# A Mamba-and-mixture-of-experts block: the second batch's head moved one step sooner

### What does this kernel compute?

```python
xn = layernorm(x)                                   # x: (2, 512, 256)
# the scan, 16 states for each of 256 channels
x_dbl = xn @ W_xproj.T                              # 64 + 16 + 16 columns
delta = softplus(x_dbl[..., :64] @ W_dt.T + b_dt)
dA = exp(delta[..., None] * A);  BX = delta[..., None] * B * xn[..., None]
h[t] = dA[t] * h[t-1] + BX[t];   y = sum over states of h * C, plus D * xn
# the experts: 8 of width 176, top 2 of a softmax router, and a shared one of 704
C = top-2 routing weights (tokens x 8)
moe = sum over e of C[:, e] * ((silu(xn @ Wg[e]) * (xn @ Wu[e])) @ Wd[e])
shared = sigmoid(xn @ Wsg) * ((silu(xn @ Sg) * (xn @ Su)) @ Sd)
out = x + y + moe + shared
```

### What was edited?

For batch 1, `turn_x`, `project_x`, `turn_small`, the router, the gates, z, `save_rows`, softplus and the transfers `add_x` and `add_delta` stand one step sooner; `make_u` stands two steps sooner. The second pair of banks serves k = 1 only, and no longer k = 3. ScalarE's `gates(1)` stands ahead of the first exponential (`decay`) of its step. VectorE makes the hidden product for k = 11 and 12, where it did for 12 and 13.

```diff
--- before.py
+++ after.py
@@ -77,7 +77,7 @@
-HERE = (3, 12, 13, 16, 20, 24, 28)
+HERE = (3, 11, 12, 16, 20, 24, 28)
 
 
 def hidden_by(k):
@@ -228,7 +228,7 @@
         Z = (ACC, ACC + 2)
 
         def banks(k):
-            return (ACC + 2, ACC + 3) if k in (1, 3) else (G, U)
+            return (ACC + 2, ACC + 3) if k == 1 else (G, U)
 
         def gate_rows(k):
             return ps[:, banks(k)[0], :] if whole(k) else ps[0:HALF, U, :]
@@ -335,7 +335,7 @@
                 for m in range(WS, CHUNKS):
                     if max(last_k(m - WS) + 1, first_k(m) - 5) == k:
                         load_w(m)
-                if k == 8:
+                if k == 7:
                     save_rows(1)
                 if k == 9:
                     for b in range(NB):
@@ -428,18 +428,18 @@
             drive_first()
             hidden(0)
             for k in range(1, NF - 1):
-                if k == 7:
+                if k == 6:
                     replicate(1)
                 if k >= LEAD:
                     drive(k - LEAD + 1)
                 for m in range(3, CHUNKS):
                     if (m == k + 2 if m < WS else k == first_k(m) - 2):
                         low_w(m)
-                if k == 5:
+                if k == 4:
                     add_x()
-                if k == 10:
+                if k == 9:
                     add_delta()
-                if k == 13:
+                if k == 11:
                     make_u()
                 if k - LEAD in SKIP:
                     add_skip(SKIP.index(k - LEAD))
@@ -592,10 +592,11 @@
                 tanh(k)
                 if k == 1:
                     normalise(TB, NT)
+                if k == 6:
+                    gates(1)
                 if LEAD <= k < NF - 1:
                     decay(k - LEAD + 1, 0)
-                if k == 7:
-                    gates(1)
+                if k == 6:
                     take_z(0)
                 if LEAD <= k < NF - 1:
                     decay(k - LEAD + 1, 1)
@@ -606,19 +607,19 @@
                     high_w(k + 3)
                 if k in SKIP:
                     skip(SKIP.index(k))
-                if k == 4:
+                if k == 3:
                     turned_x(1)
                     high_x(1)
                     negate_x()
+                if k == 4:
+                    copy_proj()
                 if k == 5:
-                    copy_proj()
+                    router_exp(1)
                 if k == 6:
-                    router_exp(1)
+                    take_z(1)
                 if k == 7:
-                    take_z(1)
+                    soft_exp_both()
                 if k == 8:
-                    soft_exp_both()
-                if k == 9:
                     soft_log_both()
                     act.preload_act_table_set("exp_and_others")
             act.wait_ge(y_final, 2 * NB)
@@ -810,7 +811,7 @@
                         weigh_h(k - LEAD, kc)
                 weigh_up(k)
                 silu(k)
-                if k == 6:
+                if k == 5:
                     logits(1)
                     choose(1)
             hidden_last(NF - 1)
@@ -821,8 +822,8 @@
         def _(pe):
             def turn_x(b):
                 if b:
-                    pe.wait_ge(q_ready, 4)
-                    pe.wait_ge(ag_ready, 4)
+                    pe.wait_ge(q_ready, 2)
+                    pe.wait_ge(ag_ready, 2)
                 for j in range(TB):
                     if b:
                         pe.wait_ge(xn_act, j + 3)
@@ -881,11 +882,9 @@
                 else:
                     pe.wait_ge(xl_ready, KC)
                 pe.wait_ge(wl_ready, m + 1)
-                if k in (2, 3):
-                    pe.wait_ge(q_ready, k - 1)
-                elif k == 4:
-                    pe.wait_ge(q_ready, 3)
-                elif k > 4:
+                if k == 2:
+                    pe.wait_ge(q_ready, 1)
+                elif k > 2:
                     pe.wait_ge(q_ready, k)
                     if not whole(k - 1):
                         pe.wait_ge(ag_ready, k)
@@ -893,11 +892,9 @@
 
             def gated(k):
                 m, b = FFN[k]
-                if k in (2, 3):
-                    pe.wait_ge(ag_ready, k - 1)
-                elif k == 4:
-                    pe.wait_ge(ag_ready, 3)
-                elif k > 4:
+                if k == 2:
+                    pe.wait_ge(ag_ready, 1)
+                elif k > 2:
                     pe.wait_ge(ag_ready, k)
                 project(m, b, banks(k)[0], 0).then_inc(g_done, 1)
 
@@ -964,19 +961,19 @@
             up(1)
             turn_gates(0)
             gated(1)
-            for k in range(2, 5):
+            for k in range(2, 4):
                 up(k)
                 gated(k)
                 down(k - 2)
             turn_x(1)
-            down(3)
-            for k in range(5, NF):
+            down(2)
+            for k in range(4, NF):
                 up(k)
                 if whole(k):
                     gated(k)
+                if k == 5:
+                    turn_small(1)
                 if k == 6:
-                    turn_small(1)
-                if k == 7:
                     turn_gates(1)
                     full_rank(1, 0)
                 if k == NF - 1:
```

### Where does the old version spend its time?

The page is one execution under the profiler, slowest core; times in us unless marked ns, Lnnn a source line. Parts: engine busy times, 40 slices in busy tenths (PEclk is TensorE's granted clock), DMA queues, the critical chain, the costliest instruction groups (busy, mean ns, idle before and its releaser), DMA issues. The chain is left out here.

```text
span 192.4 us, 2718 instructions
## 1 busy us (share of the span) xinstructions
PE 183.2 (95%) x826; PEld 141.8 (74%) x826; DVE 177.4 (92%) x270; ACT 94.8 (49%) x156; POOL 156.2 (81%) x113
## 2 busy tenths in 40 slices
PE   7889999999999999998999999999998999999992
PEld 2337788876768788876787788877876888768781
DVE  1889999998889999899999999999999998999992
ACT  2499995491376694344353723444434344342310
POOL 1054899999969997999998999889999989797500
PEclk9999999999999999999999999999999999999997
DMA  5925953989988999999799989899999946593006
GB/s 176 336 108 97 372 196 91 201 219 207 224 184 197 230 244 247 290 239 208 180 284 291 251 233 216 202 227 216 280 270 249 282 151 175 129 228 73 0 1 219
DMA packets 18617, 39.53 MB, mean 205 GB/s; under 512 B 2217, under 2 KB 4586, under 8 KB 18602
## 3 DMA queue, kind: packets, MB, share of 16 engines
q1 hardware_dynamic: 14202, 25.73, 43.2%
q0 software_dynamic: 3856, 13.11, 35.5%
q10 hardware_dynamic: 544, 0.52, 0.8%
HBM read 24.80 MB, written 1.18 MB: 135 GB/s over the span
## 5 line engine op out<-in xcount | busy, mean ns | idle before, releaser
L373 POOL TENSOR_TENSOR bx<-u,bb 128x1024 f32<-128x1024 f32 x31 | 79.5, 2563 | 0.0
L718 DVE TENSOR_TENSOR_SCAN ps<-ps,bx 128x512 f32<-128x512 f32 x64 | 74.9, 1216 | 1.0 <-POOL bx L373 1.0
L922 PE MATMUL ps<-w_r,hid 128*128 128x256 f32 (+1 forms) x272 | 64.7, 380 | 0.5 <-POOL hid L387 0.3
L922 PEld LDWEIGHTS ps<-w_r,hid 128*128 128x128 f32 (+1 forms) x272 | 50.9, 189 | 10.3 <-issue 2.7
L873 PE MATMUL ps<-xh,wg_h 128*128 128x512 f32 x132 | 56.3, 426 | 2.2 <-DVE qs L745 2.0
L562 ACT ACTIVATE th<-ps 128x512 f32<-128x512 f32 (+1 forms) x34 | 20.3, 596 | 72.5 <-PE ps L873 72.4
L873 PE MATMUL ps<-xl,wg_h 128*128 128x512 f32 x132 | 52.1, 395 | 0.0
L873 PE MATMUL ps<-xh,wg_l 128*128 128x512 f32 x132 | 52.1, 395 | 0.0
L552 ACT ACTIVATE ps<-delta,A 128x512 f32<-128x512 f32 x64 | 41.7, 685 | 7.4 <-DVE hc L729 7.4
L387 POOL TENSOR_TENSOR hid<-ag,qs 128x512 f32<-128x512 f32 (+1 forms) x26 | 37.1, 1426 | 6.0 <-DVE ag L756 5.0
L729 DVE TENSOR_TENSOR hc<-ps,cc 128x512 f32<-128x512 f32 x64 | 40.6, 678 | 0.0
(11 more groups left out here) (79 smaller groups left out, 95.7 us busy)
## 6 DMA issues: line engine op xcount, KB each, us to landing
hc<-hc POOLq DMA_DIRECT2D x21, 512.0 KB, 7.8
bb<-rows SPq DMA_DIRECT2D x32, 256.0 KB, 5.6
cc<-rows SPq DMA_DIRECT2D x32, 256.0 KB, 4.6
w_r<-w SPq DMA_DIRECT2D x17, 384.0 KB, 6.5
hc<-soft POOLq DMA_DIRECT2D x2, 512.0 KB, 5.8
out<-xt SPq DMA_DIRECT2D x3, 256.0 KB, 2.2
xt<-x SPq DMA_DIRECT2D x1, 512.0 KB, 5.4
xl<-xnT POOLq DMA_DIRECT2D x1, 512.0 KB, 6.8
```

The lines of the kernel that those rows point to most:

```text
L373: pool.tensor_tensor(bx[:, s % 2, :, :], u[:, :, tokens(b)], bs[:, None, :].to_broadcast([P, KC, L]), ALU.mult).then_inc(bx_ready, KC)
L718: dve.tensor_tensor_scan(ps[:, DA + kc, :], ps[:, DA + kc, :], bx[:, s % 2, kc, :], 0.0, ALU.mult, ALU.add).then_inc(scanned, 1)
L922: last = pe.matmul(acc(b)[:, j, :], units(hid, k)[:, j * P:(j + 1) * P], w_r[0:rows_used, m % WS, 2 * KC * P:], start=first and j % 2 == 0 ...
```

### How fast was the old version?

| What | Value |
|---|---|
| device time, median of 3 runs | 194.27 us (194.13 to 194.42) |
| the profiled execution's own time | 194.36 us |
| its span in the profile | 192.4 us |
| TensorE (PE) busy | 183.2 us, 95% |
| VectorE (DVE) busy | 177.4 us, 92% |
| GpSimd (POOL) busy | 156.2 us, 81% |
| ScalarE (ACT) busy | 94.8 us, 49% |
| PE before `up` and `gated` (L873), waiting for VectorE | 2.0 us |
| VectorE before the silu of three k in `HERE` (L750), waiting for tanh | 2.0 us |

### What was expected?

TensorE and VectorE, almost without idle time, were taken to pace each step, whichever is late. Minus 0.74, minus 0.6, plus 0.5 gave about minus 0.85 us: 193.4 us, range 192.7 to 194.5.

### What happened to the run time?

New time over old: 1.0057, so slower.

| What | Before | After |
|---|---|---|
| device time, median of 6 runs each | 194.29 us (194.06 to 195.15) | 195.84 us (194.81 to 196.43) |
| ratio of the times | 1 | 1.0057, 95% interval 1.0033 to 1.0081 |
| span, median (lowest to highest) | 192.3 us (192.1 to 192.8), 19 runs | 193.5 us (192.7 to 194.4), 13 runs |
| profiled execution's own time, and its span | 194.36, 192.4 us | 195.71, 192.8 us |
| busy: TensorE, VectorE, GpSimd | 183.2, 177.4, 156.2 us | 183.0, 177.4, 156.4 us |

The change made the kernel slower, by 0.57% or about 1.1 us (the two medians lie 1.55 us apart). No engine's busy time changed by more than 0.2 us, so the loss is waiting. Two things have to be known to read the runs. The device time holds 1.8 to 3.7 us outside the span which no trace shows: in the kernel before, near 2.0 us in about half of the executions and 2.5 to 3.7 us in the others.

The account below looks back on a forecast made before the run.

Parts of the forecast that it names:

- Plus 0.5 us: Chunk 5: a VectorE tanh wait of about 1.1 to 1.5 us replaces one of 0.76 us at chunk 6.
- 0.7 us of the bank wait left by chunk 5: Chunk 3 on TensorE starts 1.4 us later without its own banks; some 0.7 us remains by chunk 5.
- The gates in time: minus 0.74 us: First chunk of batch 1: gate weights copied a step sooner, ahead of the exponential, remove a 0.74 us wait.
- the premise that idle time of either engine, once gone, moves the end by as much: Behind the opening: TensorE and VectorE pace each step, so only their idle time going or coming moves the end.
- The product of k = 11 on VectorE in place of 13 removes the 0.61 us at k = 12: minus 0.6 us: Chunk 12: VectorE arrives later and finds the tanh done, saving 0.6 us without more work in sum.
- a danger to bx: Within the slower case: earlier transfers also delay GpSimd, whose bx the scans wait for; no separate size given.
- own way to the other side: Bank wait not made up before chunk 5, GpSimd's bx delayed: near 194.9 us; chance of slower 0.15.

Follow-up runs that it names:

- the late part put back: Changed kernel with delta's transfer back in step 10, u in step 13, hidden products of k = 12 and 13 on VectorE: 195.71 us, ratio 1.0048.

### Why was the prediction wrong?

The forecast was 193.4 us, a gain of 0.85 us; the kernel took 195.84 us. Measured: a loss of 0.57% in the device time, about 1.1 us, and of 1.2 us in the median span (first to last instruction), from 192.3 to 193.5 us.

**The main cause is the pair of banks taken from k = 3, and on top of it delta's transfer, moved into a step that already holds a transfer.** Taking the banks alone cost 2.2 us in the median time (196.86 us, against 194.63 us of the kernel before run beside it) and 1.6 us in the median span; TensorE's up product of k = 8 then begins 1.24 us later, counted from the first scan as all such delays here. The head that this makes room for gives most of that back, but not all: in the changed kernel that product is still 0.41 us late, and TensorE never catches up. With delta's transfer, u and the hidden products put back where they were, 0.45 us of span loss is left. Delta's transfer in step 9 costs another 0.65 us of span (193.4 against 192.75 us, the two kernels differing in nothing else, though measured beside different runs of the kernel before, of 192.2 and 192.3 us). The device time doesn't show this second part: it was 195.71 us with all three put back and 195.89 us with only delta sooner, since the time outside the span, which varies by itself from 1.8 to 3.7 us, was longer in the first. The rest, 0.1 us, is not above the noise. No run moved the head without taking the banks, so what the head's move costs by itself isn't known.

**"Plus 0.5 us" for the new waits in the head, with 0.7 us of the bank wait left by chunk 5: the direction was right and the size too small.** The wait itself came as forecast: TensorE began k = 3 at 27.52 in place of 26.16. But only one wait of VectorE was foreseen, 1.1 to 1.5 us at k = 5. It came with 1.33 us, and a second one of 0.68 us ahead of it at k = 4. Against 0.38 us for bx and 0.76 us for tanh that went away, the head's new waiting is 0.87 us, not 0.5 us. Nor was 0.7 us of the bank wait left by chunk 5: with the banks alone taken, TensorE was still 1.5 us late at k = 5 and 1.25 us at k = 6. And the estimate looked only at the step that holds the projection. The transposition of x (0.87 us of TensorE) and one more `down` (1.5 us) also moved a step sooner, to a place ahead of k = 4: that product began 2.1 us later than with the banks alone taken, where VectorE had no wait at k = 4.

**"The gates in time: minus 0.74 us": right as to the wait, wrong as to its worth.** The wait went, and with that and the head's new waits the scan of step 8 stood where it had stood (plus 0.08 us). But the saving was booked to the end of the kernel. Moving the gates alone, in the kernel before, shows what becomes of it: 0.92 us at VectorE's scan of step 8, but 0.45 us at TensorE's up product of k = 8, 0.34 us at k = 9, 0.33 us at k = 12 and 0.33 us at the end. The step that failed is the premise that idle time of either engine, once gone, moves the end by as much: from k = 9 to k = 12 TensorE is the engine without idle time (busy for 15.50 of 15.50 us in the kernel before, for 15.40 of 15.40 us in the changed one with the late part put back), so VectorE's saving counts only as far as TensorE starts sooner by it.

The same holds for a wait that is new. In the changed kernel the tanh of k = 9 is 0.51 us late, as it stands behind a logarithm with two table loads, where the kernel before had next to no wait. It costs the end nothing that is seen: TensorE's up product of k = 9 was late by 0.3 us before it, and with the three late parts put back it is late by 0.33 us there, 0.34 us at k = 12 and 0.34 us at the end; without the logarithm TensorE's k = 11 is no sooner (plus 0.39 against plus 0.37 us). The Trainium skill, ScalarE: Activation LUTs, section What ACT_TABLE_LOAD costs, gives about 1283 ns for the load and about 1380 ns of drain beside it. The load agrees, 1.28 us in each of these traces; no drain is seen, as the activation began within 0.03 us of the load's end.

**"The product of k = 11 on VectorE in place of 13 removes the 0.61 us at k = 12: minus 0.6 us": wrong.** The wait shrank to 0.33 us only, since TensorE was itself later there: it had waited 0.38 us for the chain's transfer (a wait of 0.78 us on the weight load) right before. And GpSimd, with the product of k = 13 given to it, let VectorE wait 0.28 us for bx. What the move did bring came later: TensorE's wait of 0.59 us for VectorE ahead of k = 15 went, and its delay fell from 0.96 us at k = 14 to 0.23 us at k = 15, of which the wait for bx took 0.36 us back by the scan of step 16. Putting the products and u back made no difference in the span that can be told from noise (0.1 us).

**What was not in the sum at all: the transfers.** The prediction named earlier transfers only as a danger to bx. They struck TensorE. GpSimd's transfers add up the states' results in chains, one link after the other, and TensorE reads the sum behind the last link. In step 9 delta's transfer goes ahead of the last link of a chain, the link then takes 10.5 us to land in place of 7.8 us, and TensorE needs it two steps later. In all five traces with delta ahead of the link TensorE waited there: 0.38 and 0.33 us in the two of the changed kernel, 1.16 us without the logarithm, and, on the weight load alone, 0.54 us with the hidden products and u put back and 0.3 us with the gates behind the exponential again. In the five traces with delta behind the link or in a step of its own it didn't wait at that turn; the one with the banks alone taken waited 0.78 us one turn earlier. That varying wait may also be why the changed kernel's spans range over 1.7 us where the kernel before has 0.7 us and the one with the late part put back 0.3 us; no trace of the changed kernel has a span above 193.2 us, so for its longest runs this is inferred.

The prediction's own way to the other side, near 194.9 us, was right that the bank wait isn't made up; the kernel took 195.84 us, and it looked for the transfers' cost in VectorE's wait for bx, which is 0.28 us, and not in TensorE's wait for a chain.

**Still open:** why a link behind delta takes longer to land, and whether delta's 0.65 us of span is ever seen in the device time.

### What carries over to other kernels?

Before a second pair of buffers is given up to make room for earlier work, look at how long the producer runs ahead on it: here it let TensorE start 1.3 us sooner, and in this kernel, where TensorE and VectorE are busy for 95% and 92% of the span, the loss wasn't made up again. A wait that goes away on one engine is worth only what it lets the engine without idle time start sooner, so follow the saving to that engine's next rows before it is booked to the end: here 0.92 us on VectorE were 0.33 us at the end. When work moves a step, list what else is in its new step on each engine and each queue: here delta's transfer came from a step without a link into one with a link.

### What did the runs show that was not expected?

A 512 KB accumulating transfer took longer with another one just ahead of it. The link of step 9 landed after 7.8 us in the kernel before (7.5 to 9.0 us in five traces), and after 10.2 to 11.3 us in five traces with delta 0.8 us ahead of it. Delta is not the only thing that lengthens a link: with the banks alone taken, TensorE waited 0.78 us at the turn of step 10, whose link took 10.6 us with no other transfer of GpSimd's in its step. A quicker ScalarE didn't make a shorter trace: without two table loads the scan of step 10 came 0.6 us sooner, and TensorE then waited 1.16 us for the same chain. And the device time outside the span was near 2.0 us in about half of the executions of one kernel and 2.5 to 3.7 us in the others, a difference as large as the effect that was studied.
